# Pair counts split over two stages, with weights fetched a stage earlier

## What was changed

Quads 0 to 29 stay in the up projection, with a projection block at every quad from 16 on. Quads 30 to 51 move into the product stage, where their 88 count matmuls are spread over the first half of the gaps between products (24 gaps to a block from block 1 on); the sums of tiles are spread over the second half. The lists that the moved quads need go to DRAM and come back. The one-hot of columns is made by four operations with a scalar per partition in place of one with a broadcast. Five of the eight row blocks of layer 1's weights are loaded while the projection runs, into a place that stays. The norm's scale and shift of blocks 0 to 7 are worked out at the end of the up projection, those of blocks 8 and 9 in the product stage.

```diff
+PRE = 5
+M1 = 30
...
-def up_phase(nc, a, t, cst, X, ps, keep, st):
+def up_phase(nc, a, t, cst, X, ps, keep, st, stage_at):
...
-        STEPS = [FIRST + 11 * k // 4 for k in range(NT + 3)]
+        STEPS = [FIRST + k for k in range(NT + 3)]
...
+        EARLY = slice(0, 8)
...
+            sp.wait_ge(s_cols, 1)
+            sp.dma_start(t["cols"], col[:, :]).then_inc(s_kept, 16)
+            sp.dma_start(t["rows"], row16[:, :]).then_inc(s_kept, 16)
+            sp.dma_start(t["along"], along16[:, :]).then_inc(s_kept, 16)
+            for m in range(M1):
...
+                if m == FIRST:
+                    sp.wait_ge(s_tab, 16 * MINE)
+                    sp.wait_ge(s_tab_g, 16 * (NS - MINE))
+                    for k in range(PRE):
+                        sp.dma_start(stage[:, k, :], a["L1_gnn_W"][k * P:(k + 1) * P, :]).then_inc(s_stage, 16)
...
+            st.part_scalar(act, EARLY, 0)
...
-                nc.vector.tensor_tensor(one_c[:, m % NR, :, :], along16[:, 0:CW].unsqueeze(1).to_broadcast([P, 4, CW]),
-                                        col16[:, cut].unsqueeze(2).to_broadcast([P, 4, CW]), ALU.is_equal).then_inc(s_one, 1)
+                for x in range(4):
+                    nc.vector.tensor_scalar(one_c[:, m % NR, x, :], along16[:, 0:CW], col[:, 4 * m + x:4 * m + x + 1], None, ALU.is_equal).then_inc(s_one, 1)
...
+                if k - 3 == EARLY.stop - 1:
+                    st.part_var(EARLY)
+            st.part_vector(dve, EARLY, 0)
...
+def attention_phase(nc, a, t, cst, X, ps, st, h1, al, ar, keep, stage_at):
...
+        COUNTS = [(m, x) for m in range(M1, LQ) for x in range(4)]
+        CHUNKS = P // 2
+        SUMS = [(c, j) for c in range(CHUNKS) for j in range(2)]
+        GAPS, AHEAD = 3 * KD, 6
+        C_END, S_AT, S_END = 4 * GAPS + 12, 4 * GAPS + 18, (NT - 1) * GAPS - 3
...
+        counts_at, sums_at = spread_over(len(COUNTS), 0, C_END), spread_over(len(SUMS), S_AT, S_END)
...
+            for k in range(PRE, KD):
+                sp.wait_ge(s_wlo, k - PRE + 1)
+                sp.dma_start(stage[:, k - PRE, :], a["L1_gnn_W"][k * P:(k + 1) * P, :]).then_inc(s_w[k - PRE], 16)
...
+            for i in range(LQ - M1):
+                sp.wait_ge(s_cout, 4 * i + 4)
+                sp.dma_start(t["tiles"][4 * (M1 + i):4 * (M1 + i) + 4, :].rearrange("x (p c) -> p x c", c=CW), pairs[:, i % NR, :, :]).then_inc(s_out[i % NR], 16)
...
+            sp.wait_ge(s_cmm, len(COUNTS))
             for c in range(CHUNKS + 2):
                 if c < CHUNKS:
                     if c >= 3:
...
+                for k in range(KD):
...
+                    for j, (x_, w_, first, end) in enumerate(((ln.hi, w_hi, k == 0, False), (ln.hi, w_lo, False, False), (ln.lo, w_hi, False, k == KD - 1))):
+                        for n in range(2):
+                            last = nc.tensor.matmul(ps[4 + 2 * (b % 2) + n][:, :], x_[:, b % 2, k, :], w_[:, k, n * HALF:(n + 1) * HALF], start=first, stop=end)
+                        if b >= 1 and not end:
+                            for i in counts_at.get((b - 1) * GAPS + 3 * k + j, []):
+                                count(i)
+                            for g in sums_at.get((b - 1) * GAPS + 3 * k + j, []):
+                                sum_of_tiles(g)
```

More of the change, by code:

```diff
@@ L955, in up_phase @@
         FIRST = 16
-        STEPS = [FIRST + 11 * k // 4 for k in range(NT + 3)]
+        STEPS = [FIRST + k for k in range(NT + 3)]
         MINE = 12
-        assert STEPS[-1] < LQ
+        EARLY = slice(0, 8)
+        assert STEPS[-1] < M1
+        stage = keep["stage"] = nc.alloc_sbuf_tensor_at("stage", [P, PRE, D], F32, offset=stage_at)
+        st.begin(ctx, "us")
+        s_cols, s_kept, s_stage = sem("columns_ready"), sem("lists_out"), sem("w_in")
         def step_at(m):
@@ L985, in _ @@
                 act.dma_start(wu[x * DH:(x + 1) * DH, :, :], a["L0_gnn_W_up"].rearrange("(h j) n -> j h n", j=DH)).then_inc(s_w, 16)
-            for m in range(LQ):
+            for m in range(M1):
                 if m >= NR:
@@ L1031, in _ @@
                 link(nc.vector.tensor_tensor(quarter[:, :], quarter[:, :], part[:, :], ALU.add))
-            nc.vector.scalar_tensor_tensor(out=col16[:, :], in0=quarter[:, :], scalar=-float(CW), in1=srcf[:, :], op0=ALU.mult, op1=ALU.add)
+            nc.vector.scalar_tensor_tensor(out=col[:, :], in0=quarter[:, :], scalar=-float(CW), in1=srcf[:, :], op0=ALU.mult, op1=ALU.add)
             link(nc.vector.scalar_tensor_tensor(out=row16[:, :], in0=quarter[:, :], scalar=float(SB), in1=dls[:, :], op0=ALU.mult, op1=ALU.add))
-            for m in range(LQ):
+            nc.vector.sem_inc(s_cols, 1)
+            for m in range(M1):
                 one_hots(m)
@@ L1087, in up @@
                 last_.then_inc(s_up, 1)
-            for m in range(LQ):
-                pe.wait_ge(s_one, m + 1)
+            for m in range(M1):
                 for x in range(4):
+                    pe.wait_ge(s_one, 4 * m + x + 1)
                     if m >= 1:
@@ L1099, in _, with sb, sem, placed @@
                     up(k - 2)
-def product_phase(nc, a, t, cst, X, ps, st, tag, weight, finish, keep, new_norm=True):
+def attention_phase(nc, a, t, cst, X, ps, st, h1, al, ar, keep, stage_at):
     with Phase(nc) as ctx:
[L1106 to L1111, removed]
-        sel = keep["sel"]
[L1113 to L1119, removed]
+        def sb(name, shape, dt=F32):
+            return ctx.enter_context(nc.sbuf_tensor("a_" + name, shape, dt))
+        def sem(name):
+            return ctx.sem("a_" + name)
+        def placed(name, shape, dt, offset):
+            return nc.alloc_sbuf_tensor_at("a_" + name, shape, dt, offset=stage_at + offset)
+        a_row = a["L1_gnn_a"].rearrange("a n -> (a n)")
+        assert -(-nc.sbuf_base // 32) * 32 == stage_at
+        sb("room", [P, PRE, D])
+        stage = keep["stage"]
+        NR = 3
+        one_r, one_c = placed("one_r", [P, NR, 4, P], F16, 0), placed("one_c", [P, NR, 4, CW], F16, NR * 8 * P)
+        pairs = placed("pairs", [P, NR, 4, CW], F16, NR * 8 * (P + CW))
+        HN, WIDE = LS // 2, 2 * CW
+        c_in, c_out = placed("c_in", [P, 3, 2, WIDE], F16, 0), placed("c_out", [P, 2, WIDE], F32, 12 * WIDE)
+        ln = LayerNormRelu(ctx, nc, "a1", ps, deep=1)
+        st.begin(ctx, "a1s")
+        w_hi, w_lo = sb("w_hi", [P, KD, D], F32R), sb("w_lo", [P, KD, D], F32R)
+        vec, prod = sb("vec", [P, 2 * D]), sb("prod", [P, D])
+        col, row16, along16 = sb("col", [P, LS]), sb("row16", [P, LS], F16), sb("along16", [P, AL], F16)
+        s_w, s_whi, s_wlo = [sem(f"w_in{k}") for k in range(PRE, KD)], sem("w_hi_out"), sem("w_lo_out")
+        s_vec, s_chain, s_listed, done = sem("vec_in"), sem("v_chain"), sem("listed"), sem("read")
+        s_lists, s_one, s_cmm, s_cout = sem("lists_in"), sem("one_hots"), sem("counted"), sem("counts_copied")
+        s_out = [sem(f"pairs_out{r}") for r in range(NR)]
+        s_cin = [sem(f"tiles_in{r}") for r in range(3)]
+        s_sum, s_cev, s_sumout = sem("tiles_summed"), sem("sums_copied"), [sem(f"counts_out{r}") for r in range(2)]
+        LATE = slice(8, NT)
+        sel = keep["sel"]
+        COUNTS = [(m, x) for m in range(M1, LQ) for x in range(4)]
[9 more added lines that the diff above has]
+        counts_at, sums_at = spread_over(len(COUNTS), 0, C_END), spread_over(len(SUMS), S_AT, S_END)
+        def within(at, b):
+            return [i for g in range((b - 1) * GAPS, b * GAPS) for i in at.get(g, [])] if b >= 1 else []
+        def quads_for(b):
+            first = {COUNTS[i][0]: g for g in counts_at for i in counts_at[g] if COUNTS[i][1] == 0}
+            return [m for m in range(M1, LQ) if (b - 1) * GAPS + AHEAD <= first[m] < b * GAPS + AHEAD]
@@ L1120, in product_phase @@
         block = ctx.enter_context(nc.Block())
[L1122 to L1124 removed]
         @block.sync
         def _(sp):
[L1128 to L1129 removed]
+            sp.dma_start(col[:, :], t["cols"]).then_inc(s_lists, 16)
+            sp.dma_start(row16[:, :], t["rows"]).then_inc(s_lists, 16)
+            sp.dma_start(along16[:, :], t["along"]).then_inc(s_lists, 16)
+            for k in range(PRE, KD):
+                sp.wait_ge(s_wlo, k - PRE + 1)
+                sp.dma_start(stage[:, k - PRE, :], a["L1_gnn_W"][k * P:(k + 1) * P, :]).then_inc(s_w[k - PRE], 16)
@@ L1130, in _ @@
+            sp.dma_start(vec[:, :], row_broadcast(a_row, 2 * D)).then_inc(s_vec, 16)
+            for i in range(LQ - M1):
+                sp.wait_ge(s_cout, 4 * i + 4)
+                sp.dma_start(t["tiles"][4 * (M1 + i):4 * (M1 + i) + 4, :].rearrange("x (p c) -> p x c", c=CW), pairs[:, i % NR, :, :]).then_inc(s_out[i % NR], 16)
+            for r in range(NR):
+                sp.wait_ge(s_out[r], 16 * len(range(r, LQ - M1, NR)))
+            sp.wait_ge(s_cmm, len(COUNTS))
             for c in range(CHUNKS + 2):
@@ L1142, in _, with w_part @@
             for r in range(2):
-                sp.wait_ge(s_cout[r], 16 * (CHUNKS // 2))
```

(135 more changed lines are left out.)

18 lines of the change are left out of this document (10 added, 8 removed).

## What the kernel has to compute

```python
x = x + gatv2(relu(layernorm(x)))     # layer 0 ends with: out @ W_up  (256 -> 1024)
h = relu(layernorm(x)) @ W            # layer 1, 1024 -> 1024
al, ar = h @ a[0, :d], h @ a[0, d:]
e = exp(-leaky_relu(al[src] + ar[dst], negative_slope=0.1))
rowsum = segment_sum(e, src)
h_prime = segment_sum(e[:, None] * h[dst], src) / (rowsum[:, None] + EPS)
x = x + elu(h_prime)
```

## The kernel as it stood

| | before |
|---|---|
| time, median of 3 (lowest, highest) | 2880.55 us (2878.38, 2887.21) |
| the profiled execution's own time | 2887.4 us |
| its span in the profile | 2885.6 us |
| TensorE matmuls busy (PE) | 2443.8 us, 85% |
| TensorE weight loads busy (PEld) | 1909.9 us, 66% |
| VectorE busy (DVE) | 1661.4 us, 58% |
| ScalarE busy (ACT) | 999.9 us, 35% |
| GpSimd busy (POOL) | 1192.7 us, 41% |

### One profiled run, no edit

The page is one execution under the profiler, slowest core; times in us unless marked ns, Lnnn a source line. Parts: engine busy times, 40 slices in busy tenths (PEclk is TensorE's granted clock), DMA queues, the critical chain, the costliest instruction groups (busy, mean ns, idle before and its releaser), DMA issues. The chain is left out here.

```text
span 2885.6 us, 36960 instructions
## 1 busy us (share of the span) xinstructions
PE 2443.8 (85%) x13188; PEld 1909.9 (66%) x13188; DVE 1661.4 (58%) x2453; ACT 999.9 (35%) x1938; POOL 1192.7 (41%) x1101
## 2 busy tenths in 40 slices
PE   2565666528789799799999999999999998989999
PEld 1464555404356477677888888888887776778887
DVE  7997999889722499333100144444445776767421
ACT  0332555434444432411211243443434444432310
POOL 0686777420272386000677534443334555600000
PEclk7696888659899899899999999999999999999999
DMA  3003555543444322342322355555555666655124
GB/s 103 1 28 90 149 146 147 82 112 101 132 131 141 102 68 65 129 159 85 102 81 77 107 179 177 164 173 165 168 168 154 182 195 181 193 200 204 34 88 130
DMA packets 203724, 367.23 MB, mean 127 GB/s; under 512 B 40347, under 2 KB 101522, under 8 KB 203414
## 3 DMA queue, kind: packets, MB, share of 16 engines
q1 hardware_dynamic: 147392, 223.46, 23.4%
q0 software_dynamic: 55072, 138.94, 18.3%
q10 hardware_dynamic: 1078, 2.47, 0.4%
HBM read 267.06 MB, written 96.18 MB: 126 GB/s over the span
## 5 line engine op out<-in xcount | busy, mean ns | idle before, releaser
L1899 PE MATMUL bank<-r_w_hi,r_hT_hi 128*128 128x512 f32 x1600 | 635.5, 397 | 12.1 <-DVE r_w_lo L1727 6.5
L1901 PE MATMUL bank<-r_w_hi,r_hT_lo 128*128 128x512 f32 x1600 | 626.9, 392 | 0.0
L1900 PE MATMUL bank<-r_w_lo,r_hT_hi 128*128 128x512 f32 x1600 | 626.5, 392 | 0.0
L1642 POOL DMA_INDIRECT r_got<-t_y,r_meta x392 | 401.1, 1023 | 482.9 <-PE bank L1869 333.9
L1771 DVE SCALAR_TENSOR_TENSOR r_got<-r_got,r_weigh,r_g_hi 128x512 fp32r<-128x512 f32 x392 | 277.5, 749 | 253.9 <-ACT r_g_hi L1677 253.3
L1899 PEld LDWEIGHTS bank<-r_w_hi,r_hT_hi 128*128 128x128 f32 x1600 | 302.4, 189 | 85.1 <-issue 12.5
L1901 PEld LDWEIGHTS bank<-r_w_hi,r_hT_lo 128*128 128x128 f32 x1600 | 302.3, 189 | 64.5
L1900 PEld LDWEIGHTS bank<-r_w_lo,r_hT_hi 128*128 128x128 f32 x1600 | 302.7, 189 | 59.9
L1296 POOL DMA_INDIRECT t_list<-rec,cell x160 | 219.8, 1374 | 284.4 <-issue 190.0
L1727 DVE TENSOR_TENSOR r_w_lo<-r_stage,r_w_hi 128x512 fp32r<-128x512 f32 x160 | 108.4, 692 | 394.1 <-ACT r_w_hi L1660 393.7
L1677 ACT ACTIVATE r_g_hi<-r_got,r_weigh 128x512 fp32r<-128x512 f32 x392 | 267.8, 719 | 183.5 <-DMA r_got<-t_y,r_meta 146.0
(11 more groups left out here) (394 smaller groups left out, 4369.2 us busy)
## 6 DMA issues: line engine op xcount, KB each, us to landing
t_y<-r_y SPq DMA_DIRECT2D x160, 256.0 KB, 2.3
r_stage<-in_L_gnn_weight_dram SPq DMA_DIRECT2D x128, 256.0 KB
t_tiles<-u_pairs SPq DMA_DIRECT2D x52, 320.0 KB, 2.5
a_c_in<-t_tiles SPq DMA_DIRECT2D x128, 130.0 KB
m_xrq<-t_xr SPq DMA_DIRECT2D x208, 64.0 KB
t_x<-x SPq DMA_DIRECT2D x20, 512.0 KB, 4.4
t_counts<-a_c_out SPq DMA_DIRECT2D x64, 100.0 KB
q_p<-t_counts SPq DMA_DIRECT2D x10, 640.0 KB, 4.7
```

Of the source, the lines that this page charges most:

```text
L1642: pool.indirect_dma_start(out=got[:, slot, :].bitcast(F32), out_offset=None, in_=t[f"y{f}"][:, :], in_offset=bass.IndirectOffsetOnAxis(ap= ...
L1899: nc.tensor.matmul(ps[s % 4][:, :], hT_hi[:, k, rows], w_hi[:, k, :], start=(k == 0), stop=False)
L1900: nc.tensor.matmul(ps[s % 4][:, :], hT_hi[:, k, rows], w_lo[:, k, :], start=False, stop=False)
L1901: last = nc.tensor.matmul(ps[s % 4][:, :], hT_lo[:, k, rows], w_hi[:, k, :], start=False, stop=(k == KD - 1))
```

## Measured

New time over old: 1.009, so slower.

The kernel after the change takes 2909.69 us (median of 5, 2903.81 to 2914.01) against 2881.09 us before in the same runs: ratio 1.009, 95% interval 1.0074 to 1.0106. It is slower by 28.6 us where 10 us less were forecast.

The account below looks back on a forecast made before the run. The prediction took TensorE with VectorE's one-hots to set the up projection's period, and TensorE to be full in the product stage. Terms -22 - 9 + 11 + 10 = -10 us gave 2870 us, 2855 to 2885 in 8 of 10.

Parts of the forecast that it names:

- 22 us less in the up projection: Up projection: one quad instead of 2.75 per block, so the next stage begins near 751 instead of 772.89: -22 us.
- 9 us less at the product's start: Product stage: weights present and early statistics done take off 6 us, TensorE's clock rising sooner some 3 us more.
- 11 us more for 88 moved count matmuls: Product stage, where TensorE is full: 88 count matmuls come in at 0.13 us of own time each, costing 11 us.
- 10 us more for stalls of the sums: Product stage's second half: about 10 us of stalls at the turn from counts to sums and behind ScalarE's evictions at block starts.
- strongest way to slower: Product stage: 64 tile chunks through a ring of three; DMA latency of 2.4 us each stalls TensorE some 40 us, 2910 us.
- put at 8.4: Up projection: a node block's period, 10 us before, falls to 8.4 us as some 2.2 us of TensorE work leaves.
- the start did not move: Up projection: scaling of the gathered table waits for its DMA until 640.65, so faster one-hots only lengthen that wait.
- in place of 744: Up projection: two short steps and ten periods of 8.4 us end the additions near 744 instead of 763.
- estimated at 7: End of the up projection: from the additions' end near 744 to the next stage's start near 751.
- the 6 and 3 us foretold: Product stage: 6 us off for weights present and statistics done, some 3 us for TensorE's clock rising sooner.

## Looking back

### Why the prediction was wrong

The forecast was 10 us faster, from 22 us less in the up projection, 9 us less at the product's start, 11 us more for 88 moved count matmuls and 10 us more for stalls of the sums. The kernel became 28.6 us slower (ratio 1.009).

- **The main cause: the same 128 sums of tiles, two matmuls each, squeezed out of nine blocks into little more than the last four, cost the product stage 92 us in place of 62.** The step that failed is the one that put this squeeze at "about 10 us of stalls": it cost 30. The forecast looked for these stalls at the turn from counts to sums and at each block's start. Waits did grow, from 7.2 to 15.5 us before the sums; but it put no price on the slow clock behind a pause, none on sums and products that alternate one by one, and kept the ring of three out of its sum. The kernel with three repairs around these sums (two pauses taken out, a chunk's two sums in one gap, deeper rings), and the split of the counts kept, took 2876.61 us (ratio to the kernel before 0.9967, 0.995 to 0.9985), and its product stage 209.0 us in place of 245.2. That is the whole loss and some 9 us more.
- **The largest part, 15 us of the stage: two pauses, and the slow clock behind them.** TensorE waited 2.58 us for tiles that had only just been written, 854 us into the execution, and 3.35 us at 870 behind statistics of the last two blocks that had been put off. After each the granted clock was low, 0.66 and 0.54 of full, much of the stretch at 1.2 GHz, and a pair of products (two 128x512 matmuls) with its sum took 1.8 us in place of 1.04. With the pauses taken out the clock stayed at 1.00, the stage was 15 us shorter, and the kernel took 2898.94 us (ratio 1.0048). The waits and the clock behind them were removed together; how the 15 us divide was not tried. The Trainium skill's page "TensorE: Matmul & The Clock Gate", section "HAM oscillation — how this bites in real kernels", says of a kernel that waits for a transfer between groups of matmuls that the clock falls in the wait and the next group starts slow. The trace agrees in that the clock fell behind a wait for tiles (0.66 over 854 to 867), but here the next pair of products still ran at the fast pace, at 857.34 with 0.73 us, and the slow ones (1.22 us) came from 858.95 on.
- **The grain, the size of the steps in which two kinds of matmul alternate.** Before, three pairs of products ran in a row and then two or three sums; after, a sum stood behind nearly every pair, and a pair between sums takes 0.66 us from start to start where one amid others takes 0.455. The prediction priced a matmul among its like, not the change from one kind to another. With the two sums of a chunk in one gap the kernel took 2901.65 us (ratio 1.0054), the stage 9 us less, although TensorE then waited 15.3 us for tiles in place of 9.8.
- **The rings.** The prediction named transfers through a ring of three as its strongest way to slower, put some 40 us on it and 2910 us on the outcome. It was right in kind and three times too large: with five and three buffers the kernel took 2897.34 us (ratio 1.0041), the stage 14 us less. That 2910 us lies within 0.3 us of what was measured is luck: TensorE waited 9.8 us for the tiles, not 40.
- **The counts in the full stage** cost 21 us in place of 11: 0.24 us each with their waits, not 0.13. In the up projection's period the prediction itself had taken them out at 0.31 us each, a price read from the trace; no run shows 0.13.
- **The up projection** gave 16 us in place of 22. Its period was 8.2 us, put at 8.4, and the start did not move (the table's DMA was waited for until 639.13, before until 640.65). But TensorE now waits in most periods 1.2 us for the addition, and its granted clock fell to 0.53 over 701 to 712 and to 0.51 over 728 to 746, where it was 1.00 before: one period took 11.2 us, and the last two additions came 9.6 and 10.7 us behind the ones before them. So the last block's addition and statistics ended at 748.8 in place of 744; the tail from there to the next stage was 6.6 us, estimated at 7. Why the clock falls there was not tried. In the four other kernels profiled with this up projection its stage took 153.8 to 159.5 us, against 154.0 here and 170.1 before.
- **The product's start** gave 14 us, somewhat more than the 6 and 3 us foretold; TensorE's waits in it fell from 19.2 to 9.3 us. With all counts kept early, and weights fetched, one-hots cheapened and statistics moved as in the change, the product stage was 14 us shorter than before and the kernel took 2876.54 us (ratio 0.9969): this part of the change is a gain by itself, even with some 7 us lost again in the up projection, where the weights' transfers held up the stores of pairs.
- **In sum** -16 - 14 + 21 + 30 = +21 us, which is the difference of the profiled executions, 2887.4 and 2908.84 us. With the three repairs the kernel is some 10 us faster than before, the very figure that was forecast, but from other terms: about -11 in the up projection, -14 at the product's start, +21 for the counts and -7 for the sums, where the forecast had -22, -9, +11 and +10. With the split undone it is as fast, so moving the counts brought nothing.

### What to carry to other kernels

When work is moved into a stage, price also what it pushes aside: here the 88 moved matmuls cost 21 us where they went and gave back 11 to 16 us where they left, and the 256 old ones, which kept their number and lost half their room, cost 30 us more. Look for the waits that the new order creates at the seam (a round trip through DRAM, a small computation put off) and at buffers sized for the old pace, and take several like matmuls at a time rather than alternate kinds one by one.

### What was unexpected of the hardware

- At the full granted clock a pair of 128x512 fp32r products took 0.455 us from start to start amid its like, 0.58 us behind a group of f16 sums, 0.66 us between two; the sums took 0.38 us for two matmuls and 0.65 us for four.
- A pause of TensorE of 3.35 us at 870 was followed by 15 us (874 to 889) in which it had no gap and yet a granted clock of 0.54. In the up projection the clock fell to 0.53 behind no wait longer than 1.2 us.
- Four comparisons of 320 f16 elements with a scalar per partition took 0.93 us where one comparison of 1280 with a broadcast took 1.49 us (median of 52). The Trainium skill's page "VectorE: DVE Perf Modes", section "The perf-mode tier table (the rule you actually need)", lists an operation with a scalar at a higher rate than one with two tensors for bf16 data in SBUF, and the trace agrees in the direction, for f16 data. Of the change's time it bought little: VectorE waited 8.44 us for the table's DMA instead of 5.73.
